# Routing from raw x, with expert weights split on two engines

## The edit

The logits are made from the raw x. x arrives in four loads; each tile is transposed as it is and multiplied, in plain float32 and without a split, with a router whose column means are subtracted. The row's scale, which leaves the choice of experts as it is, is multiplied into the difference of the two best logits later. ScalarE, not VectorE, writes the normalised tokens; they are published to HBM in one copy and not two, so that the index table has one column for the gather and one for the scatter. The index building uses the slot number computed from the position by rounding, PSUM for most of its small tables, and a separate SBUF tensor for its one-hot matrices. The softmax of the two logits, and the slots' weight addresses, come behind the index table. Low parts of the down weights are gone: that product is now plain float32, four matmuls of 128 columns in a slot where there were eight of 256 columns. Every expert's raw gate and up weights have a place of their own; GpSimd makes the low parts of experts 0 to 4, VectorE those of 5 to 7 behind the index table, both of gate and up alone. The attention weights are loaded and split later.

```diff
-WE = 3072
+WE = 2560
 # GpSimd
-                    for e in LO_POOL:
+                    rstd_pool(pool, st, f, 0, GROUPS)
+                    for e in range(LO_POOL):
                         low_part(pool, e).then_inc(w_lo_pool, 1)
...
 # ScalarE
+                    evacuate(act, 0, 0, GROUPS)
                     for e in range(2):
                         high_part(act, e)
-                route_act(act, f)
-                if f == 0:
+                    normalise_act(act, 0, 0, GROUPS)
                     for e in range(2, E):
                         high_part(act, e)
+                route_act(act, f)
...
+            act.activation(hot_j[:, :, 1, :], hot_j[:, :, 1, :], ACT.Copy, scale=no_p[:, 0:1]).then_inc(q.hot_p, 1)
...
-                    act.activation(hT_h[:, (c - 1) % 2, :], hT_p[(c - 1) % 2], ACT.Copy).then_inc(q.hTh, 1)
+                    act.activation(y_out[:, c % 2, :], y_p, ACT.Copy).then_inc(q.y, 1)
...
 # VectorE, route_dve
-            if f == 0:
-                low_part(dve, 0).then_inc(w_lo_dve, 1)
-            dve.wait_ge(q.lgB, 1)
+            dve.wait_ge(q.logit, GROUPS)
...
-            if f == 0:
-                low_part(dve, 1).then_inc(w_lo_dve, 1)
-            dve.wait_ge(q.exp2, 1)
...
-            link(dve.tensor_tensor(ge, thr_j[:, :].unsqueeze(1).to_broadcast(mj), posm.unsqueeze(2).to_broadcast(mj),
-                                   ALU.is_le))
-            link(dve.tensor_reduce(slot_at[:, :], ge, X, ALU.add))
+            link(dve.tensor_scalar(out=slot_at, in0=posm, scalar1=-(P - 1) / 2, scalar2=1.0 / P, op0=ALU.add, op1=ALU.mult))
+            link(dve.tensor_scalar(out=slot_at, in0=slot_at, scalar1=MAGIC, scalar2=None, op0=ALU.add))
+            link(dve.tensor_scalar(out=slot_at, in0=slot_at, scalar1=-MAGIC, scalar2=None, op0=ALU.add))
...
+            dve.tensor_tensor(idx[:, 0:SLOTS, 0], copy_no, idx_f[:, 0, :], ALU.add).then_inc(q.idx, 1)
...
+            dve.tensor_copy(slot_w[:, :], sef).then_inc(q.slotw, 1)
             if f == 0:
-                low_part(dve, 7).then_inc(w_lo_dve, 1)
+                for e in range(LO_POOL, E):
+                    low_part(dve, e).then_inc(w_lo_dve, 1)
+            link(dve.tensor_tensor(e2[:, :], m2[:, :], m1[:, :], ALU.subtract))
+            dve.wait_ge(q.rstd, GROUPS)
+            dve.tensor_tensor(e2[:, :], e2[:, :], rs[:, 0:TILES, 3], ALU.mult).then_inc(q.gap, 1)
+            dve.wait_ge(q.exp2, 1)
...
 # VectorE, slots_dve
-                    dve.tensor_tensor(hT_l[:, (c - 1) % 2, :], hT_p[(c - 1) % 2], hT_h[:, (c - 1) % 2, :].bitcast(f32),
-                                      ALU.subtract).then_inc(q.hTl, 1)
+                    dve.tensor_copy(hT_sb[:, (c - 1) % 2, :], hT_p[(c - 1) % 2]).then_inc(q.hTs, 1)
...
 # VectorE, attention
-                if it is None and c == TILES + 1:
-                    dve.wait_ge(a_pv, 2 * TILES)
-                    norm_dve(dve, 1, 0)
...
 # TensorE
-                        ins = pe.transpose(SB[i % 2][:, P * k:P * (k + 1)], xn_all[:, 4 * i + k, 0:D], ident[:, :])
+                        ins = pe.transpose(SB[i % 2][:, P * k:P * (k + 1)], x_sb[:, 4 * i + k, :], ident[:, :])
...
-                        for part, src in enumerate((hT_h, hT_l)):
-                            ins = pe.matmul(y_p, src[:, r, P * k:P * (k + 1)], flat[:, ds(w_down + (2048 + 256 * k), 2 * D)],
-                                            start=(k == 0 and part == 0), stop=(k == 3 and part == 1))
+                        ins = pe.matmul(y_p, hT_sb[:, r, P * k:P * (k + 1)], flat_32[:, ds(w_down + (2048 + D * k), D)],
+                                        start=(k == 0), stop=(k == 3))
```

More of the change, by code:

```diff
@@ L20 @@
 KROWS = 3 * HD
-WE = 3072
+WE = 2560
+MAGIC = 12582912.0
 EPS = 1e-5
@@ L208, in macaron_kernel @@
         xg_p = PVB[:, 0:P]
-        y_p = MISC[:, 0:2 * D]
-        logit_p = MISC[:, 256:512].rearrange("p (k h e) -> p k h e", k=TILES, h=2)
-        x_loaded, small_loaded, w_raw = sem("x_loaded"), sem("small_loaded"), [sem(f"w_raw{i}") for i in range(4)]
+        y_p = MISC[:, 0:D]
+        lg = MISC[:, 256:384].rearrange("p (n e) -> p n e", e=E)
+        mean_p = MISC[:, 384:384 + E]
+        r1, r2, one2_p = (ST0[:, P * k:P * (k + 1)].rearrange("p (n e) -> p n e", e=E) for k in range(3))
+        cmp = ST0[:, 3 * P:4 * P].rearrange("p (e n) -> p e n", e=E)
+        mm = ST1[:, 0:E * E].rearrange("p (a b) -> p a b", a=E)
+        sl_e = ST1[:, 64:64 + E]
+        incl = ST1[:, 72:72 + E]
+        posf = ST1[:, 80:80 + COPIES].rearrange("p (n k) -> p n k", k=2)
+        slot_at = ST1[:, 112:112 + COPIES]
+        row_at = ST1[:, 144:144 + COPIES]
+        no_ap = ST1[:, 176:176 + COPIES]
+        se = ST1[0:1, 512:512 + SLOTS * E].rearrange("p (j e) -> p j e", e=E)
+        sef = ST1[0:1, 512 + SLOTS * E:512 + SLOTS * E + SLOTS]
+        copy_no = ST1[:, 880:880 + SLOTS]
+        x_loaded, small_loaded, w_raw = [sem(f"x_loaded{i}") for i in range(4)], sem("small_loaded"), [sem(f"w_raw{i}") for i in range(4)]
+        router_loaded, w_down_loaded, ident_ready = sem("router_loaded"), sem("w_down_loaded"), sem("ident_ready")
+        mean_ready, centred, kz_zero = sem("mean_ready"), sem("centred"), sem("kz_zero")
         init_ready, zeroed, hop_init = sem("init_ready"), sem("zeroed"), sem("hop_init")
@@ L293, in sync_program, with gate_up_weights @@
         def sync_program(sp):
-            sp.dma_start(x_sb[:, :, :], x_in.rearrange("(n p) d -> p n d", p=P)).then_inc(x_loaded, 16)
-            sp.dma_start(w_small[:, :], w_att).then_inc(small_loaded, 16)
+            sp.dma_start(w_small[:, 4 * D:4 * D + E], w_att[:, 4 * D:4 * D + E]).then_inc(router_loaded, 16)
+            for i in range(2):
+                load_x(sp, i)
+            def gate_up_weights(e):
+                wait(sp, w_hi_done, e - 3)
+                sp.dma_start(stage[:, e, :].rearrange("p (k f) -> p k f", k=2),
+                             w_gate_up[e:e + 1].rearrange("e k p f -> p (e k) f")).then_inc(w_raw[e % 4], 16)
+            for e in range(4):
+                gate_up_weights(e)
+            sp.wait_ge(kz_zero, 1)
+            sp.dma_start(x_tok[0:PADS, :].rearrange("(n p) d -> p n d", p=P),
+                         kz[:, 0:2, :].rearrange("p a (b d) -> p (a b) d", d=D).bitcast(f32)).then_inc(zeroed, 16)
+            gate_up_weights(4)
+            publish(sp, 0)
+            for e in range(5, E):
+                gate_up_weights(e)
+            for e in range(E):
+                sp.dma_start(w_exp[:, e, 2048:2560].bitcast(f32).rearrange("p (c d) -> p c d", c=4),
+                             w_down[e:e + 1].rearrange("e (c p) d -> p (e c) d", p=P)).then_inc(w_down_loaded, 16)
+            sp.dma_start(w_small[:, 0:4 * D], w_att[:, 0:4 * D]).then_inc(small_loaded, 16)
             sp.dma_start(bqk_sb[:, :], b_qk).then_inc(small_loaded, 16)
@@ L316, in sync_program @@
                              stack[:, 0:2 * S].rearrange("p (k s) -> p k s", k=2).bitcast(f32)).then_inc(hop_init, 16)
+            sp.wait_ge(hop_init, 32)
             sp.wait_ge(init_ready, 2)
[L319 to L324, removed]
             for r in range(2):
@@ L342, in sync_program, with load_x @@
             sp.wait_ge(stored_out, 16 * 4)
+        def load_x(eng, i):
+            eng.dma_start(x_sb[:, 4 * i:4 * i + 4, :], x_in[4 * i * P:4 * (i + 1) * P, :].rearrange("(n p) d -> p n d", p=P))\
+                .then_inc(x_loaded[i], 16)
         def publish(sp, f):
             q = ffn[f]
[L347 to L350, removed]
+            for i in range(GROUPS):
+                sp.wait_ge(q.xn, i + 1)
+                sp.dma_start(x_tok[PADS + 4 * i * P:PADS + 4 * (i + 1) * P, :].rearrange("(n p) d -> p n d", p=P),
+                             xn_all[:, 4 * i:4 * i + 4, :]).then_inc(q.rows, 16)
         def attention_sp(sp):
@@ L461, in gpsimd_program @@
             st.link(pool.memset(ident[:, :], 0.0))
+            pool.affine_select(out=ident[:, :], in_=ident[:, :], compare_op=ALU.not_equal, fill=1.0,
+                               base=0, pattern=[[-1, P]], channel_multiplier=1)
+            pool.memset(mean_w[:, :], 1.0 / D).then_inc(ident_ready, 1)
             pool.memset(ones_b[:, :], 1.0)
             st.link(pool.memset(before[:, :, :], 1.0))
[L464 to L468, removed]
+            for k, value in enumerate((-0.5, 1.5, EPS, -1.0)):
+                pool.memset(halves[:, k, :], value)
+            pool.memset(idx[:, SLOTS:SLOTS + 1, :].bitcast(f32), 0.0)
+            st.link(pool.memset(sel[:, TILES:TILES + 1, :], 0.0))
             pool.affine_select(out=upper[:, :], in_=ones_b[:, :], compare_op=ALU.is_gt, fill=0.0,
@@ L479, in gpsimd_program @@
+                    (slot_m[:, :], [[1, SLOTS]], 0, 0), (col[:, :], [[1, P]], 0, 0),
                     (no_a[:, :, :], [[1, TILES], [TILES, 2]], 1, 0), (no_p[:, :], [[1, 1]], 0, 1),
                     (pad_no[:, :], [[0, SLOTS // RING], [P, RING]], P - PADS, 1)):
```

(106 more changed lines are left out.)

297 lines of the change are left out of this document (106 added, 191 removed).

## The computation

```python
x = x + 0.5 * moe(layernorm(x), W_gate, We_gate, We_in, We_out)
x = x + attention(layernorm(x), Wqkv, bqkv, Wo, bo)
x = x + 0.5 * moe(layernorm(x), W_gate, We_gate, We_in, We_out)

def moe(h, ...):              # 8 experts, width 512, two for each token
    probs = softmax(h @ W_gate)
    topw, topi = top_k(probs, 2)
    topw = topw / sum(topw)
    y_e = (silu(h @ We_gate[e]) * (h @ We_in[e])) @ We_out[e]
    return sum over the two chosen experts of topw * y_e
```

## Where the time went without the edit

| What | Value |
|---|---|
| Median of 3 runs | 674.75 us (673.54 to 674.81) |
| Span of the profiled execution | 674.1 us |
| TensorE matmul, VectorE, ScalarE, GpSimd busy | 528.2, 451.7, 359.5, 307.1 us |
| x landed in SBUF | 7.03 us after the span's start |
| Four transposes of a group of four tiles, first layer | 1.10 us |
| 16 logit matmuls (two groups), first layer | 3.29 us |
| The chain that ended last, by engine | PE 52%, DVE 21%, issue 8%, POOL 8%, DMA 6% |

### One profiled run, no edit

The page is one execution under the profiler, slowest core; times in us unless marked ns, Lnnn a source line. Parts: engine busy times, 40 slices in busy tenths (PEclk is TensorE's granted clock), DMA queues, the critical chain, the costliest instruction groups (busy, mean ns, idle before and its releaser), DMA issues.

```text
span 674.1 us, 12777 instructions
## 1 busy us (share of the span) xinstructions
PE 528.2 (78%) x3440; PEld 364.6 (54%) x3441; DVE 451.7 (67%) x979; ACT 359.5 (53%) x675; POOL 307.1 (46%) x658
## 2 busy tenths in 40 slices
PE   0601699999943899999999999998631599999960
PEld 0501588888842454445444544442331488888860
DVE  4699366666632888888888888881338466566645
ACT  1350355555521137888888888889410255555530
POOL 4373588888842112222222233111320478888840
PEclk9999999999985559999999999999855599999995
DMA  8660011111113343544455444410121011111106
GB/s 270 209 196 1 24 44 47 44 46 44 47 37 87 80 89 83 130 116 102 111 114 116 99 105 118 113 37 24 49 81 44 24 37 48 42 44 47 43 32 187
DMA packets 110375, 54.07 MB, mean 80 GB/s; under 512 B 72896, under 2 KB 96832, under 8 KB 110336
## 3 DMA queue, kind: packets, MB, share of 16 engines
q1 hardware_dynamic: 105216, 43.10, 25.3%
q0 software_dynamic: 5120, 10.50, 5.3%
HBM read 30.89 MB, written 22.68 MB: 79 GB/s over the span
## 4 chain that ended last, share of the span: by engine, by line
PE 52%; DVE 21%; issue 8%; POOL 8%; DMA 6%; ACT 3%; SPq 1%; POOLq 0%; DVEq 0%; ACTq 0%
PE S L1223 10%; PE PVB L1251 8%; PE MISC L1203 8%; DVE mx L1057 6%; PE ST L1236 4%; PE ST L1195 4%; POOL big L544 3%; PE S L1187 2%; PE S L1189 2%; PE ST L1189 2%; PE S L1188 2%; PE ST L1187 2%; PE ST L1188 2%; POOL y_tok L554 2%; DMA big<-x_tok,row_now 2%
## 5 line engine op out<-in xcount | busy, mean ns | idle before, releaser
L1057 DVE TENSOR_REDUCE mx<-S 128x1 f32<-128x512 f32 x256 | 170.9, 683 | 34.4 <-PE S L1223 32.6
L731 ACT ACTIVATE big<-ST 128x1024 f32<-128x1024 f32 x128 | 130.4, 1021 | 26.0 <-PE ST L1236 24.2
L1223 PE MATMUL S<-stack,qz 128*128 128x512 f32 x256 | 123.7, 491 | 8.1 <-DVE mx L1057 3.0
L1203 PE MATMUL MISC<-w_exp,stack 128*128 x640 | 95.8, 292 | 2.7 <-DVE big L1006 2.7
L997 DVE TENSOR_TENSOR big<-ST,big 128x512 f32<-128x512 f32 x80 | 55.3, 692 | 61.3 <-ACT big L703 46.1
L1223 PEld LDWEIGHTS S<-stack,qz 128*128 128x128 f32 x256 | 51.9, 204 | 78.5 <-DVE mx L1057 47.5
L544 POOL DMA_INDIRECT big<-x_tok,row_now x80 | 80.3, 1004 | 13.6 <-issue 13.6
L554 POOL DMA_INDIRECT y_tok<-big,row_now x80 | 79.9, 999 | 12.6 <-issue 9.7
L1203 PEld LDWEIGHTS MISC<-w_exp,stack 128*128 128x128 f32 x640 | 81.2, 189 | 3.5 <-issue 3.5
L1236 PE MATMUL ST<-stack,kz 128*128 128x512 f32 x256 | 82.5, 405 | 0.6 <-ACT big L731 0.2
L1000 DVE TENSOR_TENSOR stack<-ST,stack 128x512 fp32r<-128x512 f32 x80 | 55.4, 692 | 25.2 <-ACT stack L707 25.2
(11 more groups left out here) (164 smaller groups left out, 869.6 us busy)
## 6 DMA issues: line engine op xcount, KB each, us to landing
stack<-qk_hop SPq DMA_DIRECT2D x16, 512.0 KB, 4.0
qk_hop<-qk_hl SPq DMA_DIRECT2D x96, 64.0 KB, 2.0
big<-in_w_gate_up SPq DMA_DIRECT2D x8, 512.0 KB, 5.0
x_tok<-xn_v SPq DMA_DIRECT2D x4, 1024.0 KB, 6.8
att_hop<-o_sb SPq DMA_DIRECT2D x16, 256.0 KB, 4.2
qz<-qk_hop SPq DMA_DIRECT2D x64, 48.0 KB
big<-in_w_down SPq DMA_DIRECT2D x8, 256.0 KB, 5.4
yg<-y_tok SPq DMA_DIRECT2D x16, 128.0 KB, 2.2
```

What stands on the lines that cost most here:

```text
L731: act.activation(prob[:, cp, b, :, :].rearrange("p c s -> p (c s)"), ST[k % 2][:, :], ACT.Exp, scale=HD ** -0.5).then_inc(a_exp, 1)
L1057: dve.tensor_reduce(mx[:, c % 2, u:u + 1], SB[u % 2][:, :], X, ALU.max).then_inc(a_max, 1)
L1203: ins = pe.matmul(y_p, src[:, r, P * k:P * (k + 1)], flat[:, ds(w_down + (2048 + 256 * k), 2 * D)], start=(k == 0 and part == 0), stop=(k ...
L1223: pe.matmul(SB[u % 2][:, :], qz[:, b, P * ch:P * (ch + 1)], k_st(r), start=True, stop=True).then_inc(a_s, 1)
```

## A guess before measuring

Two serial routing chains ahead of the slots, where TensorE waits, were to shrink, with TensorE still bounding the slots: 25 us in the first layer plus 10 in the second, 35 of 674.75, giving 640 us, range 629 to 654.

## Measured

Change in run time: -6.9%.

The changed kernel takes 628.18 us (median of 4 runs, 627.84 to 628.97) against 674.78 us (673.54 to 675.63): a ratio of 0.9312, 95% interval 0.9299 to 0.9325, 46.6 us faster. The profiled executions span 626.1 and 674.1 us, 48.0 apart.

A forecast was written before the change was run, and what follows sets the result against it.

The forecast's parts named there:

- a first layer 25 us shorter: First mixture layer's routing: 16 us gained before the choice of experts, 14 after it, 5 given back; 25 us gained.
- Choice of experts in the first layer: First layer's routing: raw transposes and logits let the choice begin near 16 us instead of 31.99; 16 us gained.
- Index building of the first layer: First layer, choice to first gather: low parts, softmax, slot addresses and large comparison leave or shrink; 36.9 to 23 us.
- Weights' high parts on ScalarE: First layer's routing: these, and the low parts on GpSimd, should end just before the index table; no size given.
- 5 us given back: First layer, behind the index table: three low parts, addresses and softmax delay VectorE's first slot work; 5 us lost.
- The second layer 10 us shorter: Second layer's routing, last residual to gather: about 7 us and 4 us gained, 1 taken back; 10 us.
- The logits' path: Second layer: logits need about 4 us without statistics, normalising and split, and VectorE is not blocked; about 7 us gained.
- The index and gather part: Second layer's routing: shorter index building gives 4 us, the late softmax takes 1 back.
- The slots themselves gain nothing: Slots of the mixture layers: TensorE is busy 60.00 of 60.00 us, so less VectorE and ScalarE work gains 0.
- float32 down product at about 0.95 us: In each slot: the plain float32 product needs about the 0.95 us of the eight matmuls it replaces.
- The rival: 80 slots: float32 product takes twice 0.95 us, 76 us more, kernel 716 us; strongest way to slower, slower given 0.05.

## Looking back

### Why the prediction was wrong, and where it was right

The prediction was 640 us, from 629 to 654, as a first layer 25 us shorter, a second layer's routing 10 us shorter and unchanged slots; the kernel took 628.18 us, 46.6 less than before, just below the range. The direction and the two places were right, and the sizes too small.

The main cause of the 46.6 us is that the logits no longer wait for normalised tokens. With only that undone, and ScalarE's order changed to match, the changed kernel took 650.63 us, 22.5 us of the gain lost, in both layers. The second cause is in the first layer's index building: VectorE no longer waits there for GpSimd. With GpSimd's low parts left out, and zeros written far ahead in their place, the kernel before took 663.37 us instead of 675.24, so those waits cost it 11.9 us; with its tables moved from PSUM to SBUF, the changed kernel took 634.07 us, 5.9 us slower. What remains is smaller. Two VectorE low parts left the chain (about 3.6 us in the trace before, part of which had covered a wait for TensorE), the index work is 3.2 us shorter in the second layer, and the slots gained 6.4 us. In the first layer 2.2 us of the shorter index work are lost again, in the wait for ScalarE's one-hot scaling.

Step by step:

- Choice of experts in the first layer near 16 us, 16 gained: right in size, 16.11 us, 15.9 gained, but partly by luck. The terms set for it, x at 7.03 us and four groups of 1.10 and 1.65 us, come to 18.0 if nothing overlaps. In the trace the first transposes began at 5.25 us, behind the first of the four loads. And about 2.7 us of the old way look like a wait of the normalising for GpSimd's zero writes (3.78 us for four operations of which the next four took 1.11), which the prediction did not have.
- Index building of the first layer from 36.9 to 23 us, 14 gained: right in size (21.63 us, 15.2 gained), wrong in its reason. It was put down to low parts, softmax and a large comparison that leave VectorE. The largest share was waiting for GpSimd: in the trace before, operations of 0.29 us took up to 2.44 us beside a GpSimd low part. The softmax's two operations of 2.32 and 0.91 us were mostly such waits, not work. The second layer, where the same index building took 22.57 us with GpSimd idle, would have shown it.
- Weights' high parts on ScalarE ending just before the index table needs it: wrong by a little. The last ended at 32.03 us and the one-hot scaling behind it at 33.28, VectorE's tables at 32.66; VectorE waited 3.02 us for the product that needs both, 0.81 in the second layer.
- 5 us given back by low parts, addresses and softmax behind the index: mis-sized, 2.7 us, and by another way. VectorE was ready before the second gather landed. What waited was a GpSimd operation of one element per partition between the two gathers, 2.95 us beside VectorE's low parts. With those on GpSimd too, it took 0.21 us and the kernel 628.28 us: no gain left, and the first gate product still came 6.1 us behind the gather, with TensorE able to begin on the first gather's rows 4.4 us after its issue (2.9 in the kernel before).
- The second layer 10 us shorter: 12.9 in the trace. The logits' path was taken to give 7; with the end of attention it gave 9.5 (2.9 and 6.6), and with the logits made from normalised tokens again 3.0 and 6.4 of it were lost. The index and gather part gave 3.4 where 4 less 1 was set.
- "The slots themselves gain nothing", with the float32 down product at about 0.95 us: this step failed most. The slots of the two layers took 3.4 and 3.0 us less, 6.4 in all. The product measured 0.89 us, 0.06 less, which 80 slots make 4.8 us on the engine that was busy 60.00 of 60.00 us. With the eight fp32r matmuls put back alone (on gate and up columns, so that the output is another) it took 0.95 us again and the slots took 0.8 and 2.4 us more. That is half of the slots' gain in the traces; the times of that run (628.27 to 631.59 us) do not separate from those of the changed kernel. Of the half that this run kept, 2.0 us lie in the last three slots of the two layers, where VectorE's 0.30 us between ScalarE's copy and TensorE's next product is gone: work called off the path was on it there. The last 1.2 us stay open.
- The rival, a float32 product of twice 0.95 us and 716 us in all: excluded by the 0.89 us.

Against the predicted 35 us, the traces' 48.0 us (1.4 more than the medians) hold 6.4 more from the slots, 3.4 more from the first layer, 2.9 more from the second layer's routing with attention's end, and small remainders.

### What to carry to other kernels

When the same code runs twice in a kernel, compare its two passes operation by operation: an operation that takes 0.29 us in one and 2.20 in the other is waiting, even though the profile counts it as busy. If the slow pass shares its time with GpSimd, give each VectorE operation of the chain at most one SBUF input, and a TENSOR_SCALAR none (from PSUM it took 0.20 us beside the low parts, as in the second layer), the large ones too, since freeing only the small ones moved the wait to the large ones. Where several engines each hold part of a start-up, taking one off the chain shows the next one close behind: here the last weight load and one ScalarE operation behind it.

### What the runs showed of the hardware

- VectorE operations with two SBUF inputs took as long as the GpSimd low part beside them still ran (2.20 us for one of 0.29), and with one input in PSUM they took 0.30 us beside the same GpSimd work. Not every GpSimd operation did this: beside a power on 12 columns (2.32 us, from 11.14 us on) in the kernel before, one of 256 columns with two SBUF inputs took 0.39 us, and 0.42 in the changed kernel, where no such power ran beside it. TENSOR_SCALAR operations with their one input in SBUF were stretched as well (0.56 us became 2.51, bf16 of 1,280 columns); a reciprocal (0.25 us in either layer) and the reductions were not.
- It works the other way, and longer: one GpSimd operation on one element per partition took 2.95 us beside three VectorE low parts that follow one another (38.41 to 41.88 us), not let in between them; the one before, with VectorE on small tables in PSUM, took 0.19. In the kernel before, a low part of 2.35 us took 3.61 (from 51.82 us on) beside VectorE's large comparison, which ended at 53.24.
- TENSOR_SCALAR operations were also longer beside zero writes of GpSimd into SBUF: four of the normalising took 3.78 us in the kernel before. The next four took 1.11 us there, with no zero write beside them, and 1.63 in the run whose zero writes go on until 30.3 us.
- Four plain float32 matmuls of 128 columns (eight records in the trace) took 0.89 us of TensorE, and eight fp32r matmuls of 256 columns 0.95, at the same granted clock of 1.00: one accurate product costs no more than the split pair here, and saves the split's work on two other engines.
